# Attention with relative positions: the position tail moves into the output bank, and transposes go by 64 rows

### Which function is being tuned?

```python
q = (x @ Wq + bq).reshape(B, S, H, dh)      # S = 4096, H = 4, dh = 64, B = 2
p = (pe @ Wpos).reshape(S, H, dh)
content_score = jnp.einsum('bshd,bthd->bhst', q + u_bias, k)
pos_score = jnp.einsum('bshd,thd->bhst', q + v_bias, p)
pos_score = rel_shift(pos_score)            # each query's row moves by one place more
score = (content_score + pos_score) / np.sqrt(D)
attn = jax.nn.softmax(score, axis=-1)
ctx = jnp.einsum('bhst,bthd->bshd', attn, v)
```

### What does the change do?

The tail no longer has a bank: TensorE adds it into columns 129 to 256 of the output sums' bank, VectorE copies it out together with the sums of a tile three tiles earlier (the first three tails by copies of their own), and GpSimd copies it on into the buffer that the DMA stores. The freed bank goes to the transposes, which now have three. Each 128x128 transpose becomes two of 64 rows and 64 columns, one for each half of the partitions, written to different banks; a chunk takes two of the three banks in turn. `turn` waits for the first low half of the chunk before only; `high_part` reads the two banks in one instruction and, where the third bank lies between them, waits for both low halves of the chunk before. The store of a tile's last chunk waits for GpSimd's copy, and in that loop step the read from the table is issued ahead of it.

```diff
@@ -1967,6 +1967,7 @@
     AHEAD = 6
     POS = 12
     W = seq + P
+    LEAD = POS // QT
     VW = 2 * HD + 1
     sc = 1.0 / (math.sqrt(C) * SCORE_SCALE)
 
@@ -1985,13 +1986,12 @@
         run_max = m.sb("run_max", [P, 2, QT])
         neg_max = m.sb("neg_max", [P, 2])
         r_sum = m.sb("r_sum", [P, 2])
-        o_all = m.sb("o_all", [P, 2, VW])
+        o_all = m.sb("o_all", [P, 2, VW + P])
         o_sum = m.sb("o_sum", [P, 2, HD])
         o_out = m.sb("o_out", [P, 2, HD])
         g_ps = m.psum("g_ps", [P, CH])
-        tail_ps = m.psum("tail_ps", [P, 512])
         s_ps = m.psum("s_ps", [P, CH])
-        t_ps = m.psum("t_ps", [P, 8, P])
+        t_ps = m.psum("t_ps", [P, 3, 8, HD])
         o_ps = m.psum("o_ps", [P, 512])
 
         const_in, zeros_made = m.sem("const_in"), m.sem("zeros_made")
@@ -2007,6 +2007,7 @@
         scored, added, maxed, exped = m.sem("scored"), m.sem("added"), m.sem("maxed"), m.sem("exped")
         turned, hi_made, lo_half, weighed = m.sem("turned"), m.sem("hi_made"), m.sem("lo_half"), m.sem("weighed")
         o_copied, o_step, ctx_made = m.sem("o_copied"), m.sem("o_step"), m.sem("ctx_made")
+        tail_made = m.sem("tail_made")
         stored = [m.sem(f"stored{p}") for p in range(2)]
         ctx.callback(m.clear_semaphores)
         block = ctx.enter_context(nc.Block())
@@ -2014,6 +2015,18 @@
         def head_of(g):
 
             return g // batches, g % batches
+
+        def bank_of(n, i):
+
+            return (2 * n + i) % 3
+
+        def banks(n):
+
+            return sorted((bank_of(n, 0), bank_of(n, 1)))
+
+        def by_half(tile):
+
+            return tile.rearrange("p k (a q) -> p a k q", a=2)
 
         @block.sync
         def _(sp):
@@ -2075,6 +2088,8 @@
                 t, c = n // QT, n % QT
                 wide = CH + (P if c == QT - 1 else 0)
                 sp.wait_ge(g_copied, n + 1)
+                if c == QT - 1:
+                    sp.wait_ge(tail_made, t + 1)
                 if n >= 4 * QT:
                     sp.wait_ge(added, n - 4 * QT + 1)
                 sp.dma_start(g_tab[t % 4, :, c * CH:c * CH + wide], g_sb[:, c * CH:c * CH + wide]).then_inc(g_out[c], 16)
@@ -2096,9 +2111,12 @@
             for i in range(8, 15):
                 load_piece(0, i)
             for n in range(N + 3):
+                last = n % QT == QT - 1
+                if n >= 3 and last:
+                    read_pos(n - 3)
                 if n < N:
                     write_g(n)
-                if n >= 3:
+                if n >= 3 and not last:
                     read_pos(n - 3)
                 slot = n - POS
                 g, at = slot // per_head + 1, slot % per_head
@@ -2132,10 +2150,10 @@
                     return [(q, x0, x1, shift) for q, x0, x1, shift in ((here, lo, edge, 2 + seq - B), (after, edge, hi, 1 - B))
                             if x1 > x0]
 
-                def high(to, lo, hi):
+                def high(to, lo, hi, fresh=True):
                     for q, x0, x1, shift in parts(lo, hi):
                         nc.tensor.matmul(to[:, x0 - lo:x1 - lo], qv_sb[:, g % 2, q], p_sb[:, h % 2, 0, shift + x0:shift + x1],
-                                         start=(x0 == lo), stop=False, skip_group_check=True)
+                                         start=(fresh and x0 == lo), stop=False, skip_group_check=True)
 
                 def low(to, lo, hi, half):
                     src = slice(half * HD, (half + 1) * HD)
@@ -2149,12 +2167,14 @@
                 first = c * CH
                 if not low_rows:
                     if c == QT - 1:
-                        high(tail_ps[:, 0:P], seq, W)
+                        if t >= 1:
+                            pe.wait_ge(o_copied, t)
+                        high(o_ps[:, VW:VW + P], seq, W, fresh=t < LEAD)
                     high(g_ps[:, 0:512], first, first + 512)
                     high(g_ps[:, 512:CH], first + 512, first + CH)
                 else:
                     if c == QT - 1:
-                        low(tail_ps[:, 0:P], seq, W, 1)
+                        low(o_ps[:, VW:VW + P], seq, W, 1)
                     low(g_ps[:, 0:512], first, first + 512, 0)
                     low(g_ps[:, 512:CH], first + 512, first + CH, 1).then_inc(placed, 1)
 
@@ -2183,10 +2203,12 @@
 
             def turn(n):
                 pe.wait_ge(exped, n + 1)
+                if n >= 1:
+                    pe.wait_ge(lo_half, 2 * n - 1)
                 for k in range(8):
-                    if n >= 1 and k % 4 == 0:
-                        pe.wait_ge(lo_half, 2 * n - 1 + k // 4)
-                    tr = nc.tensor.transpose(t_ps[:, k, :], s_sb[:, n % RING, k * P:(k + 1) * P], id_sb[:])
+                    for half, bank in enumerate(banks(n)):
+                        src = slice(half * HD, (half + 1) * HD)
+                        tr = nc.tensor.transpose(t_ps[:, bank, k], s_sb[src, n % RING, k * P:(k + 1) * P], id_sb[src, src])
                 tr.then_inc(turned, 1)
 
             def weigh(n):
@@ -2194,8 +2216,8 @@
                 g, i = t // tiles, t % tiles
                 if i == 0 and c == 0:
                     pe.wait_ge(v_in[g % 2], 32 * (g // 2 + 1))
-                if c == 0 and t >= 1:
-                    pe.wait_ge(o_copied, t)
+                if c == 0:
+                    pe.wait_ge(o_copied, LEAD + t)
                 pe.wait_ge(hi_made, n + 1)
                 for k in range(8):
                     nc.tensor.matmul(o_ps[:, 0:VW], hi_sb[:, n % 2, k, :], v_sb[:, g % 2, c * 8 + k, :],
@@ -2242,18 +2264,27 @@
 
             def low_part(n):
                 dve.wait_ge(hi_made, n + 1)
-                for half in range(2):
-                    ks = slice(half * 4, half * 4 + 4)
-                    nc.vector.tensor_tensor(lo_sb[:, n % 2, ks], t_ps[:, ks], hi_sb[:, n % 2, ks],
-                                            ALU.subtract).then_inc(lo_half, 1)
+                for i in range(2):
+                    bank = bank_of(n, i)
+                    half = banks(n).index(bank)
+                    nc.vector.tensor_tensor(by_half(lo_sb[:, n % 2])[:, half], t_ps[:, bank],
+                                            by_half(hi_sb[:, n % 2])[:, half], ALU.subtract).then_inc(lo_half, 1)
+
+            def take_first_tail(j):
+                dve.wait_ge(placed, QT * (j + 1))
+                if j >= 2:
+                    dve.wait_ge(tail_made, j - 1)
+                nc.vector.tensor_copy(o_all[:, (j + LEAD) % 2, VW:VW + P], o_ps[:, VW:VW + P]).then_inc(o_copied, 1)
 
             def take_output(t):
                 dve.wait_ge(weighed, QT * (t + 1))
-                nc.vector.tensor_copy(o_all[:, t % 2], o_ps[:, 0:VW]).then_inc(o_copied, 1)
+                dve.wait_ge(tail_made, min(t + LEAD - 1, n_tiles))
+                wide = VW + P if t + LEAD < n_tiles else VW
+                nc.vector.tensor_copy(o_all[:, t % 2, 0:wide], o_ps[:, 0:wide]).then_inc(o_copied, 1)
 
             def finish(t):
                 par = t % 2
-                dve.wait_ge(o_copied, t + 1)
+                dve.wait_ge(o_copied, LEAD + t + 1)
                 nc.vector.reciprocal(r_sum[:, par:par + 1], o_all[:, par, 2 * HD:VW]).then_inc(o_step, 1)
                 nc.vector.tensor_tensor(o_sum[:, par], o_all[:, par, 0:HD], o_all[:, par, HD:2 * HD],
                                         ALU.add).then_inc(o_step, 1)
@@ -2263,7 +2294,9 @@
                 nc.vector.tensor_scalar(o_out[:, par], o_sum[:, par], r_sum[:, par:par + 1], 1.0 / V_SCALE,
                                         ALU.mult, ALU.mult).then_inc(ctx_made, 1)
 
-            for n in range(1 - AHEAD, N + 2):
+            for n in range(1 - POS, N + 2):
+                if n <= 0 and n % QT == 0:
+                    take_first_tail((n + POS) // QT - 1)
                 if 0 <= n - 1 + AHEAD < N:
                     add_max(n - 1 + AHEAD)
                 if n >= 1 and n % QT == 0:
@@ -2280,15 +2313,17 @@
                 act.wait_ge(placed, n + 1)
                 if t >= 1:
                     act.wait_ge(g_out[c], 16 * t)
-                if c == QT - 1:
-                    nc.scalar.activation(g_sb[:, seq:W], tail_ps[:, 0:P], ACT.Copy)
                 nc.scalar.activation(g_sb[:, c * CH:(c + 1) * CH], g_ps[:], ACT.Copy).then_inc(g_copied, 1)
 
             def high_part(n):
                 act.wait_ge(turned, n + 1)
                 if n >= 2:
                     act.wait_ge(weighed, n - 1)
-                nc.scalar.activation(hi_sb[:, n % 2], t_ps[:], ACT.Copy).then_inc(hi_made, 1)
+                first, second = banks(n)
+                if n >= 1 and second - first == 2:
+                    act.wait_ge(lo_half, 2 * n)
+                nc.scalar.activation(by_half(hi_sb[:, n % 2]), t_ps[:, first:second + 1:second - first], ACT.Copy
+                                     ).then_inc(hi_made, 1)
 
             def exponentials(n):
                 t, c = n // QT, n % QT
@@ -2310,8 +2345,18 @@
```

(10 more changed lines are left out.)

### What did one profiled run look like?

How to read it: one execution, slowest core, us unless ns; L and a number is a source line. 1 busy time by engine, 2 the same in 40 slices (tenths; PEclk the granted TensorE clock), 3 DMA queues, 4 the chain that set the end, 5 groups by cost and what they waited for, 6 DMA issues and landing times. The chain is left out here.

```text
span 4912.9 us, 111359 instructions
## 1 busy us (share of the span) xinstructions
PE 4598.8 (94%) x42376; PEld 3086.3 (63%) x42376; DVE 3864.4 (79%) x7469; ACT 3970.4 (81%) x5063; POOL 661.9 (13%) x740
## 2 busy tenths in 40 slices
PE   7789797869999999999999999999999999978996
PEld 4467565536666666666666666666666666656674
DVE  7689654848888888888888888888888888867676
ACT  3377543649999999999999999999999999964542
POOL 3255432520000000000000000000000000002120
PEclk9999898979999999999999999999999999989998
DMA  6787433789999999999999999999999999961112
GB/s 185 206 193 178 109 103 124 237 273 335 359 363 342 360 356 347 345 352 357 351 355 358 340 347 360 348 361 359 357 340 352 359 339 341 338 216 43 43 34 69
DMA packets 521306, 1367.50 MB, mean 278 GB/s; under 512 B 54080, under 2 KB 238528, under 8 KB 515968
## 3 DMA queue, kind: packets, MB, share of 16 engines
q1 hardware_dynamic: 494016, 1320.13, 76.9%
q0 software_dynamic: 18112, 32.56, 2.6%
q10 hardware_dynamic: 8704, 8.39, 0.9%
HBM read 707.53 MB, written 653.33 MB: 277 GB/s over the span
## 5 line engine op out<-in xcount | busy, mean ns | idle before, releaser
L2247 DVE TENSOR_TENSOR f_lo<-f_t_ps,f_hi 128x512 f16<-128x512 f32 x2048 | 1319.6, 686 | 362.2 <-ACT f_hi L2291 308.8
L2297 ACT ACTIVATE f_s<-f_s,f_neg_max 128x1024 f32<-128x1024 f32 x1024 | 1171.8, 1144 | 3.1 <-DVE f_neg_max L2240 2.9
L2189 PE MATMUL f_t_ps<-f_id,f_s 128*128 128x128 f32 x8192 | 1121.9, 280 | 9.4 <-DVE f_lo L2247 9.4
L2285 ACT ACTIVATE f_g<-f_g_ps 128x1024 f32<-128x1024 f32 x1024 | 1051.4, 1027 | 90.9 <-PE f_g_ps L2144 49.9
L2189 PEld LDWEIGHTS f_t_ps<-f_id,f_s 128*128 128x128 f32 x8192 | 871.8, 140 | 377.4 <-issue 296.1
L2291 ACT ACTIVATE f_hi<-f_t_ps 128x1024 f16<-128x1024 f32 x1024 | 1050.6, 1026 | 13.2 <-PE f_t_ps L2189 12.4
L2233 DVE CUSTOM_DVE_ANT_0 f_s<-f_s_ps,f_s,f_run_max 128x1024 f32<-128x1024 f32 x768 | 979.9, 1276 | 32.1 <-issue 18.7
L2201 PE MATMUL f_o_ps<-f_v,f_hi 128*128 128x129 f16 x8192 | 651.2, 221 | 0.4 <-ACT f_hi L2291 0.4
L2137 PE MATMUL f_g_ps<-first_p,first_qv 128*128 128x512 f16 (+1 forms) x2240 | 617.8, 365 | 28.6 <-DMA first_p<-p_tab 20.4
L2171 PE MATMUL f_s_ps<-f_k,f_qc 128*128 128x512 f16 x2048 | 611.8, 380 | 26.5 <-DVE f_run_max L2233 25.7
L2201 PEld LDWEIGHTS f_o_ps<-f_v,f_hi 128*128 128x128 f16 x8192 | 563.8, 98 | 12.1 <-ACT f_hi L2291 0.5
(11 more groups left out here) (230 smaller groups left out, 5819.7 us busy)
## 6 DMA issues: line engine op xcount, KB each, us to landing
f_s<-g_tab SPq DMA_DIRECT2D x1024, 512.0 KB, 6.1
g_tab<-f_g SPq DMA_DIRECT2D x768, 512.0 KB, 4.8
g_tab<-f_g SPq DMA_DIRECT2D x256, 576.0 KB, 4.4
qk_t<-qkv_qk_o SPq DMA_DIRECT2D x32, 512.0 KB
q_tab<-tab_qo SPq DMA_DIRECT2D x16, 1024.0 KB, 5.2
win_q<-qk_t POOLq DMA_DIRECT2D x60, 256.0 KB, 8.3
win_v<-v_strips SPq DMA_DIRECT2D x64, 224.0 KB
v_strips<-qkv_v_o SPq DMA_DIRECT2D x128, 88.0 KB
```

The lines of the kernel that those rows point to most:

```text
L2189: tr = nc.tensor.transpose(t_ps[:, k, :], s_sb[:, n % RING, k * P:(k + 1) * P], id_sb[:])
L2247: nc.vector.tensor_tensor(lo_sb[:, n % 2, ks], t_ps[:, ks], hi_sb[:, n % 2, ks], ALU.subtract).then_inc(lo_half, 1)
L2285: nc.scalar.activation(g_sb[:, c * CH:(c + 1) * CH], g_ps[:], ACT.Copy).then_inc(g_copied, 1)
L2297: nc.scalar.activation(s_sb[:, n % RING], s_sb[:, n % RING], ACT.Exp, bias=neg_max[:, t % 2:t % 2 + 1], scale=sc).then_inc(exped, 1)
```

### What were the times without the change?

| | before |
|---|---|
| time, median of 3 | 4910.57 us (4908.94 to 4925.14) |
| the profiled execution | 4914.82 us, its span 4912.9 us |
| TensorE matmul busy | 4598.8 us (94%) |
| TensorE weight load busy | 3086.3 us (63%) |
| VectorE busy | 3864.4 us (79%) |
| ScalarE busy | 3970.4 us (81%) |
| GpSimd busy | 661.9 us (13%) |
| mean granted TensorE clock | 0.977 |

### What did the forecast say?

TensorE was taken to bound the attention stage at 3.15 us a chunk, its work falling to 2.75 us, with transfers allowing about 5%; 2.7% of 3,250 us, about 87 us, gave 4,823 us, range 4,740 to 4,935 us.

### Did it help?

Change in run time: -1.1%.

| | before | changed |
|---|---|---|
| time, median | 4914.89 us (4908.94 to 4925.14) | 4863.93 us (4855.66 to 4868.48) |
| ratio, 95% interval | | 0.9892 (0.9869 to 0.9916) |
| the profiled execution | 4914.82 us, span 4912.9 us | 4855.66 us, span 4853.8 us |
| TensorE matmul busy | 4598.8 us | 4387.0 us |
| VectorE busy | 3864.4 us | 3879.0 us |

What follows compares the result with a forecast made beforehand.

Steps and rivals of the forecast that it cites:

- The 64-row transposes run in pairs and take about 0.55 us: Attention stage, TensorE: sixteen 64-row transposes, pairs running together, take about 0.55 us per chunk where eight took 0.93 us.
- neither a pair nor a single piece took the 116 ns of a 128-row transpose: Rivals: a pair taking 116 ns, about 4,905 us (within 0.3%: 0.16); each piece taking 116 ns, about 5,860 us (slower: 0.22).
- the forecast's 0.4 us off TensorE's list: Attention stage: TensorE's work per chunk falls to 2.75 us from 3.15 us; the 0.4 us won't all come through.
- TensorE bounds the kernel before: Attention stage: TensorE hardly rests, with 3.15 us between the first transposes of successive chunks, 1,024 chunks in all.
- The transfers set what comes through, about 2.7%: Attention stage: transfers allow about 5%, with latency growing before that; 2.7% of 3,250 us taken, about 87 us.
- Its ceiling of 5%: Attention stage: chunks move 353 GB/s on average, at most 371 GB/s at DMA share 0.99, so transfers allow about 5%.
- late data would stall VectorE's additions: Attention stage: transfer latency grows before the 5% is reached and stalls VectorE's additions; no separate size given.
- ScalarE is relieved of the tail's copy: Attention stage: the tail's copy, 10.8 us in 500, leaves ScalarE, which would need about 470 of 500 us.
- VectorE's wider copy is small: Attention stage: VectorE gets 128 columns more in one copy per tile, called small; no time given.
- The later store of the tail has slack: Attention stage, table ring: the tail's later store has slack; no time given.

### Why the forecast of a gain was right, and what it had wrong

**The main cause.** The change shortens TensorE's list by about 0.4 us a chunk, from 3.18 us, but the changed kernel takes 3.16 us a chunk, because two other limits lie close below. The first is a ring of waits that passes through three engines: addition on VectorE, content product and place product on TensorE, copy of the place product and high part on ScalarE, two low halves on VectorE, next addition but one. It takes about 6.16 us for two chunks, 3.08 us a chunk. The second is the transfers, which at a DMA share of 1.00 (365 GB/s) allow 3.09 us a chunk. With the transfers alone cut to 60% (213 instead of 357 GB/s, share 0.66; half of the position scores left out) the changed kernel took 3.08 us a chunk and 4778.1 us. With TensorE's place product alone put ahead of its content product, which takes the addition out of the ring, it took 3.09 us and 4784.4 us. With both it took 2.96 us and 4655.8 us. So the one removal is worth 86 us, the other 80 us, and both 208 us.

**The account, in microseconds of the whole kernel.** Sixteen half transposes take 0.59 to 0.65 us instead of 0.93 for eight, and the step into them is 0.09 us shorter: about 410 less work for TensorE. With light transfers, where TensorE's list alone held the kernel before (4878.1) and the ring holds the changed one (4778.1), 100 come through. Without the ring not all of the other 310 would: at 2.96 us a chunk TensorE's reordered list was full, and ScalarE nearly (2494 of 2500 us). With full transfers 51 come through (4914.9 to 4863.9), 49 fewer. What the trace shows for these is late data: VectorE's additions stood idle 67.0 us in a stretch of 2,500 us instead of 17.8, a wait that no run with light transfers has. The DMA queue also waited 549.9 us instead of 55.9 for stores to land before it could issue reads, but it waited 396.4 us with the tail's new way alone, which took no longer than the kernel before, so this wait is no price by itself.

- *The 64-row transposes run in pairs and take about 0.55 us, by the example of the 64-row matmuls that start together.* Right: 0.59 to 0.65 us, so neither a pair nor a single piece took the 116 ns of a 128-row transpose, and the forecast's 0.4 us off TensorE's list holds. The Trainium skill (TensorEngine Tiling (Array Packing), Gotcha 1: PSUM Pressure) says that different row tiles write to different PSUM banks, since they can't use the same one at once. The two halves of each transpose do go to two banks here; what they would take in one bank was not tried.
- *TensorE bounds the kernel before.* Right: with light transfers it was busy for 2500 of 2500 us and the kernel fell only to 4878.1 us. The forecast took 3.15 us for every chunk, which is that of a chunk without tail; the mean was 3.21 us.
- *The transfers set what comes through, about 2.7%.* This step failed as the account of what limits the gain. It counted the engines' loads and the transfer rate, and missed that engines below full load can hold each other in a ring. The transfers alone would have let the kernel go to 4784.4 us, 2.7% below the kernel before, as the run with the place product first and full transfers shows; with the ring as well, 1.1% was left. Its ceiling of 5% came from a stretch of 40 us at 371 GB/s; over 2,500 us no run moved more than 365 GB/s against 352 before, 3.7%. That late data would stall VectorE's additions came true (17.8 to 67.0 us idle; the median 512 KB store took 5.6 us to land instead of 4.8). That 4,823 us lay within 1% of 4863.9 us is partly luck: the limit that the forecast left out, 3.08 us a chunk, happens to lie beside the one that it named, 3.09 us. The Trainium skill (TensorEngine Tiling (Array Packing), PSUM Bottleneck) warns that tiling speeds up TensorE but not the emptying of PSUM. The trace agrees in part: the copies out of PSUM stand in the ring, but ScalarE was busy for only 2326 of 2500 us, and with the place product first and light transfers it was busy for 2494 us.
- *ScalarE is relieved of the tail's copy.* True, and worth nothing by itself: with the tail's new way alone, where TensorE's old list holds the kernel, it took 4916.6 us, ratio 1.0 to the kernel before. What it is worth beside the shorter transposes was not measured.
- *VectorE's wider copy is small.* Small in load: 426 ns for 257 columns in the changed kernel against 294 ns for 129 before, once a tile:

```profile
L2252 DVE COPY f_o_all<-f_o_ps 128x129 f32<-128x129 f32 x39 | 11.5, 294 | 16.4 <-PE f_o_ps L2205 16.4
```

```profile
L2283 DVE COPY f_o_all<-f_o_ps 128x257 f32<-128x257 f32 x39 | 16.6, 426 | 2.2 <-PE f_o_ps L2227 1.7
```

  But it stands on VectorE ahead of the low halves, a place where the ring can pass, and 0.13 us in each of 256 tiles is at most 34 us. How much of that was paid wasn't measured by itself.
- *The later store of the tail has slack.* Right for the old pace: with the tail's new way alone the DMA queue waited 381.7 us for GpSimd's copy in 2,500 us, and the time didn't move. With the shorter chunk that delay and the longer way of the transfers add up in the same queue; how much of the 49 us is the tail's was not separated.

### What carries over to other kernels?

Before shortening the engine that looks full, follow the waits around: write down who waits for whom from one addition (or any step) to its next, and sum the durations. If that ring is only 3% shorter than the full engine's list, as here (3.08 against 3.18 us), 3% is the most that a faster engine gives until the ring is cut. Work out the same number for the transfers (3.09 us here): with two limits this close, removing either gave 80 or 86 us, and removing both 208 us. The cut can be cheap: another order of the same matmuls gave more (80 us) than the change did (51 us), though it made TensorE's list longer. And check each new order for the ring that it closes; one swap in ScalarE's list cost 11% over the changed kernel (5411.8 against 4863.9 us).

### What did the runs show of the hardware?

- Two float32 transposes of 64 rows in different halves of the partitions take 37 ns a piece in a row of sixteen (0.59 us), against 116 ns for one of 128 rows (0.93 us for eight): a pair costs 63% of the transpose that it replaces.
- In a row of matmuls a pair of 64 rows and 512 columns holds TensorE for 0.22 to 0.23 us when 64-row transposes follow, and for 0.31 to 0.32 us when a 128-row instruction follows: about 0.1 us for the change of rows.
- One core's transfers, mostly 512 KB stores and reads of one table in HBM, bytes of both directions together, ran at 365 GB/s over 2,500 us with the DMA share at 1.00, and at 213 GB/s with 0.66 when each transfer was cut to about half. The Trainium skill (DMA: Bandwidth & Descriptors, Specifications) gives about 358 GB/s for HBM per core, half of what a stack gives its two cores; this measurement, with one core running the kernel, stands slightly above it.
- The median time from issue to landing of a 512 KB read was 6.2 us in the kernel before and 6.3 us in the changed one; 256 KB reads with the DMAs at about two thirds landed in 2.9 to 3.3 us.
